# A two-layer attention kernel: the order of the lead-in transfers changed

**Profiler page.** The page is one execution under the profiler, slowest core; times in us unless marked ns, Lnnn a source line. Parts: engine busy times, 40 slices in busy tenths (PEclk is TensorE's granted clock), DMA queues, the critical chain, the costliest instruction groups (busy, mean ns, idle before and its releaser), DMA issues.

```text
span 640.9 us, 10539 instructions
## 1 busy us (share of the span) xinstructions
PE 501.3 (78%) x3333; PEld 319.8 (50%) x3333; DVE 390.7 (61%) x978; ACT 340.4 (53%) x658; POOL 256.1 (40%) x372
## 2 busy tenths in 40 slices
PE   2641796989979689988888799888888998865584
PEld 1310364566545457655555576555556654433273
DVE  1730475646556565685566766765775675644896
ACT  2521564656665575765565766556675665432220
POOL 3700253424435443444545533445453434751000
PEclk9955597979898988999898999999988999975885
DMA  8379989999999899999989999999999999600002
GB/s 214 93 206 272 373 321 334 351 335 334 355 361 346 312 331 362 347 348 385 337 299 355 370 352 335 363 380 355 329 373 336 352 338 379 254 1 1 0 1 65
DMA packets 78494, 185.16 MB, mean 289 GB/s; under 512 B 7192, under 2 KB 36376, under 8 KB 69976
## 3 DMA queue, kind: packets, MB, share of 16 engines
q1 hardware_dynamic: 76824, 183.01, 82.0%
q10 hardware_dynamic: 1520, 1.22, 0.6%
q0 software_dynamic: 96, 0.26, 0.4%
HBM read 90.09 MB, written 94.37 MB: 288 GB/s over the span
## 4 chain that ended last, share of the span: by engine, by line
PE 41%; DMA 18%; DVE 15%; ACT 8%; issue 7%; SPq 7%; POOL 3%; POOLq 0%; ACTq 0%; DVEq 0%
DMA windows<-work 16%; PE bank L1386 9%; PE bank L1322 7%; PE bank L1398 6%; PE bank L1376 4%; PE bank L1442 4%; PE bank L1468 3%; SPq L381 2%; ACT work L730 2%; DVE work L994 2%; PE bank L1354 2%; DVE xn L1094 2%; DVE work L974 2%; DVE arena L337 2%; DMA w_nat<-in_L_attn_Wv 1%
## 5 line engine op out<-in xcount | busy, mean ns | idle before, releaser
L564 POOL TENSOR_SCALAR work<-work,s_max 128x512 f32<-128x512 f32 x256 | 183.7, 718 | 264.0 <-DVE s_max L994 263.4
L744 ACT ACTIVATE arena<-bank 128x512 f32<-128x512 f32 x256 | 152.4, 607 | 102.0 <-PE bank L1386 101.6
L730 ACT ACTIVATE work<-bank 128x512 f32<-128x512 f32 x192 | 114.4, 598 | 120.6 <-DMA windows<-work 62.5
L1386 PE MATMUL bank<-small,work 128*128 128x128 f32 x1024 | 160.9, 281 | 4.0 <-POOL work L564 3.6
L1322 PE MATMUL bank<-rp_st,qv_st 72*128 72x128 bf16 (+2 forms) x768 | 123.3, 272 | 45.8 <-ACT work L730 33.3
L994 DVE CUSTOM_DVE_ANT_0 work<-bank,arena 128x512 f32<-128x512 f32 x172 | 117.6, 685 | 66.6 <-PE bank L1376 66.4
L1386 PEld LDWEIGHTS bank<-small,work 128*128 128x128 f32 x1024 | 132.3, 146 | 48.8 <-issue 20.8
L974 DVE COPY work<-bank 128x512 f32<-128x512 f32 x128 | 88.1, 689 | 74.6 <-PE bank L1322 73.8
L1322 PEld LDWEIGHTS bank<-rp_st,qv_st 72*128 72x128 bf16 x768 | 63.5, 105 | 113.8 <-ACT work L730 54.3
L1376 PE MATMUL bank<-k_st,qu_st 72*128 72x512 bf16 x256 | 101.5, 396 | 1.2 <-DVE s_max L994 1.2
L994 DVE CUSTOM_DVE_ANT_0 work<-bank,w_nat 128x512 f32<-128x512 f32 x84 | 57.4, 685 | 37.1 <-PE bank L1376 36.9
(11 more groups left out here) (189 smaller groups left out, 479.4 us busy)
## 6 DMA issues: line engine op xcount, KB each, us to landing
windows<-work SPq DMA_DIRECT2D x64, 1280.0 KB, 8.6
arena<-windows SPq DMA_DIRECT2D x43, 1024.0 KB, 9.5
w_nat<-windows SPq DMA_DIRECT2D x21, 1024.0 KB, 9.5
qv_st<-qv_parts SPq DMA_DIRECT2D x96, 48.0 KB
qu_st<-qu_parts SPq DMA_DIRECT2D x96, 48.0 KB
k_st<-k_parts SPq DMA_DIRECT2D x96, 48.0 KB
l_rows<-qkv_st SPq DMA_DIRECT2D x3, 768.0 KB, 11.3
work<-l_rows SPq DMA_DIRECT2D x1, 2304.0 KB, 11.9
```

The lines of the kernel that those rows point to most:

```text
L564: pool.tensor_scalar(s_sb[:, U % 4, :], s_sb[:, U % 4, :], -1.0, s_max[:, U % 8:U % 8 + 1], ALU.mult, ALU.add).then_inc(S["shifted"], 1)
L730: act.activation(raw_spot(g), raw_bank(g), ACT.Copy).then_inc(S["raw_act"], 1)
L744: act.activation(probT[:, n % 2, :, i * P:(i + 1) * P], B(2 + U % 2).rearrange("p (c q) -> p c q", c=TPB), ACT.Exp, scale=SCALE).then_inc( ...
L1386: ins = pe.transpose(B(2 + U % 2)[:, c * P:(c + 1) * P], s_sb[:, U % 4, c * P:(c + 1) * P], ident)
```

**Old kernel.**

| what | before |
|---|---|
| median of three runs | 648.37 us (646.35 to 651.25) |
| profiled execution: its own time | 642.69 us |
| profiled execution: span | 640.9 us |
| busy PE, DVE, ACT, POOL (share of the span) | 78%, 61%, 53%, 40% |
| moved by DMA | 185.16 MB, mean 289 GB/s |
| share of the chain that ended last: PE, DMA, DVE | 41%, 18%, 15% |

**Computes.**

```python
# L0: x is (4, 512, 128), H = 16, d_head = 8
xn = layernorm(x)
q, k, v = heads(xn @ Wq.T), heads(xn @ Wk.T), heads(xn @ Wv.T)
rp = (sin_rpe @ Wr.T).reshape(2 * Lq - 1, H, d_head).transpose(1, 0, 2)
AC = einsum('bhid,bhjd->bhij', q + u_bias, k)
BD = rel_shift(einsum('bhid,hjd->bhij', q + v_bias, rp))   # row i is shifted by i
s = softmax((AC + BD) / sqrt(d_head)) @ v
g = silu(ffn(xn, w_gate, w_up, w_down))                    # int weights
x = x + s * g
# L1: attention over the 4 batches (Wqkv, Wproj), gate from 8 experts (Wr, Wi, Wo)
```

**Modification.** Five transfers of weights and inputs that SyncE issues at the start (Wqkv, Wproj, Wr1, Wi, the last three batches of x) now wait until x of batch 0, Wr, Wq, Wk and Wv have landed. The three integer weights, issued by ScalarE, come after ScalarE's first copy. The position operands of heads 4 to 15, one load before, are two: heads 4 to 7, and heads 8 to 15, the latter issued in the loop over heads. The stores and loads of the first strips stand ahead of other transfers in SyncE's order.

```diff
-        ld_rp = [sem(f"ld_rp{i}") for i in range(2)]
+        ld_rp = [sem(f"ld_rp{i}") for i in range(3)]
@@ sync
             sp.dma_start(w_nat[:, WV, :], Wv).then_inc(in_w0, 16)
+            sp.wait_ge(in_x[0], 16)
+            sp.wait_ge(in_wr, 16)
+            sp.wait_ge(in_w0, 48)
             sp.dma_start(w_nat[:, WQKV:WQKV + 3, :], Wqkv...).then_inc(in_w1, 16)
...
             def load_rp(k, lo, hi):
-                sp.wait_ge(rp_out[k], 16 * SLOTS)
+                sp.wait_ge(rp_out[min(k, 1)], 16 * SLOTS)
...
             store_part(0)
             load_rp(0, 0, AHEAD)
             load_qv(0)
-            load_qv(1)
             store_part(1)
             store_part(2)
+            load_qv(1)
+            store_window(0)
+            load_quk(0)
             store_rp(1, AHEAD, H)
-            load_quk(0)
-            load_rp(1, AHEAD, H)
+            store_window(1)
+            load_rp(1, AHEAD, 2 * AHEAD)
+            load_window(0)
+            store_window(2)
+            load_qv(2)
+            load_window(1)
+            store_window(3)
+            load_qv(3)
             sp.dma_start(wo1, Wo.rearrange("e h d -> h e d")).then_inc(in_w1, 16)
-            for n in range(AHEAD):
-                if n >= 2:
-                    load_window(n - 2)
-                store_window(n)
-                if n % GROUP == 1:
-                    load_qv((n + 3) // GROUP)
             load_quk(1)
...
             for n in range(PAIRS):
                 b, at = l1_step(n)
+                if n == 1:
+                    load_rp(2, 2 * AHEAD, H)
@@ scalar
-            act.dma_start(w_int[:, 0:3, :], w_gate...).then_inc(in_wint, 16)
-            act.dma_start(w_int[:, 3:6, :], w_up...).then_inc(in_wint, 16)
-            act.dma_start(w_int[:, 6:9, :], w_down...).then_inc(in_wint, 16)
...
             act.wait_ge(S["turned_a"], 1)
             act.activation(wT_all[:, 0:L], B(0), ACT.Copy).then_inc(S["evac_a"], 1)
+            act.dma_start(w_int[:, 0:3, :], w_gate...).then_inc(in_wint, 16)
+            act.dma_start(w_int[:, 3:6, :], w_up...).then_inc(in_wint, 16)
+            act.dma_start(w_int[:, 6:9, :], w_down...).then_inc(in_wint, 16)
@@ tensor, raw()
-                    if n in (0, AHEAD):
+                    if n in (0, AHEAD, 2 * AHEAD):
                         pe.wait_ge(ld_rp[n // AHEAD], 48)
```

More of the change, by code:

```diff
@@ L640, in _ @@
             act.dma_start(ub_col[:, :], u_bias.rearrange("h (d o) -> (h d) o", o=1)).then_inc(in_bias, 16)
-            act.dma_start(w_int[:, 0:3, :], w_gate.rearrange("(k p) c -> p k c", p=P)).then_inc(in_wint, 16)
-            act.dma_start(w_int[:, 3:6, :], w_up.rearrange("(k p) c -> p k c", p=P)).then_inc(in_wint, 16)
-            act.dma_start(w_int[:, 6:9, :], w_down.rearrange("d (k h) -> d k h", k=3)).then_inc(in_wint, 16)
             def deviations_0(lo, hi):
@@ L684, in _ @@
             act.activation(wT_all[:, 0:L], B(0), ACT.Copy).then_inc(S["evac_a"], 1)
+            act.dma_start(w_int[:, 0:3, :], w_gate.rearrange("(k p) c -> p k c", p=P)).then_inc(in_wint, 16)
+            act.dma_start(w_int[:, 3:6, :], w_up.rearrange("(k p) c -> p k c", p=P)).then_inc(in_wint, 16)
+            act.dma_start(w_int[:, 6:9, :], w_down.rearrange("d (k h) -> d k h", k=3)).then_inc(in_wint, 16)
             act.wait_ge(S["init"], 3)
```

**After the run.** The kernel now needs 1.3% less time.

| what | before | after |
|---|---|---|
| median (12 runs each, taken side by side) | 649.81 us (646.35 to 654.92) | 642.39 us (636.49 to 649.76) |
| ratio | | 0.9867, 95% interval 0.9834 to 0.9899 |
| profiled execution: time / span | 642.69 / 640.9 us | 641.98 / 640.2 us |
| moved by DMA | 185.16 MB | 185.16 MB |

The change makes the kernel 1.33% faster, which is 8.6 us of 649.8 (6.6 to 10.8 by the interval). All ratios here are of fast runs, those within 1.5% of the fastest run of their kernel, which leaves out three of the 12 of after; by the medians of all runs the gain is 7.4 us. The runs of one kernel spread over 1 to 2%, so a single pair of traces is read here by its early stretch and not by its end.

A forecast was written before the change was run, and what follows sets the result against it. The prediction took the kernel to be bound by its transfers over most of its length. It summed 4.5 + 4.5 + 1.5 = 10.5 us, from 648.4 to about 638 us, 8 times in 10 between 629 and 646.

The forecast's parts named there:

- Only idle time before the steady stretch can be won, not TensorE's stand: First 60 us: only the DMA engines' idle time, about 17 us, can be won, not all of TensorE's idle time.
- TensorE's stand of 20.12 us: TensorE's wait during the first strip stores: most was to go with the strip first, only 4 to 5 us counted.
- The held weights: Opening transposes: with about a third of the bytes ahead, their last weight was to land 4 to 5 us earlier.
- the wait of 9.01 us: Opening: flight time of the last weight the transposes want, put down to 3.4 MB moved ahead of it in 16 us.
- The strip order: First strip stores ahead of position and query operands: 4 to 5 us of idle DMA time, plus 1 to 2 us after.
- idle share: DMA engines' idle part of TensorE's 20 us wait, when they were 79% and 89% busy: 4 to 5 us counted.
- smoother filling: After TensorE's 20 us wait at the first strips: a further gain of 1 to 2 us, entered as 1.5.
- the 16.19 us of the first strip store: Lead-in: the first strip stores' flight time, put down to position and query operands ahead of them.
- The postponed loads return in the full stretch: Loads put behind the first strips come back where DMA is full, so only 4 to 5 of 20 us count.
- The clock: TensorE's granted clock of 0.50 from 32 to 60 us may recover earlier, but buys little where transfers bind.
- The other side: Weights late for TensorE's weight transposes, late position operands stalling strips: about 656 us; slower by over 1% had chance 0.05.

**Why the prediction came out right, point by point.**

**The main cause.** The change moves transfers forward into the first 120 us, and the stretch behind is no slower for it. The kernel moves 185.16 MB; from 120 to 550 us, where the DMA engines are nearly full, it moves them at 345 GB/s (345 and 349 in two profiles of before). (The Trainium skill, DMA: Bandwidth & Descriptors, Specifications, gives a limit of about 358 GB/s of HBM traffic for one core. The 345 GB/s lie 4% under it, but from 100 to 120 us the traces show 375 GB/s before and 387 after, so here it is no ceiling.) So the time falls by what is moved earlier. In the first 120 us the changed kernel moved 285 GB/s x 120 us = 34.2 MB, the kernel before 31.4 and 31.9 MB in two profiles. 2.3 to 2.8 MB at 345 GB/s are 6.6 to 8.0 us, and the measured gain is 8.6 us (6.6 to 10.8). Both halves of the change carry it: with the weights held back alone the kernel gained 3.0 us (1.1 to 4.9), with the new strip order and the three pieces alone 5.8 us (3.4 to 8.3).

How far this account is shown: the bytes depend on where they are counted. By 140 us the changed kernel leads by 1.0 to 1.2 MB (2.8 to 3.6 us), by 300 us by 1.8 to 2.2 MB (5.1 to 6.2 us). Counted at 120 us against the mean of the two profiles of before, with the weights held back alone the lead is 1.1 MB, or 3.3 us, and 3.0 were measured; with the late piece loaded twice, less the 1.18 MB of the second load, it is 0.1 MB, or 0.3 us, and the gain was gone. With the new order alone it is only 0.6 MB, or 1.8 us, below the 5.8 measured and its interval (the medians of all runs give 3.9). So for the held weights trace and time agree; for the strip order the time shows a gain that its one trace does not account for.

**Only idle time before the steady stretch can be won, not TensorE's stand.** Right. The third strip came 21.9 us earlier, and 17.7 us of lead at its store were 10.3 two strips later and 5 to 6 at the strips 10 and 30. One step on the way was wrong: with the strip first, most of TensorE's stand of 20.12 us was to go, but it became stands of 3.34, 5.08 and 9.05 us, and 17.5 us of it are left. The forecast took no harm, as it counted only 4 to 5 of the 20 us.

**The held weights: 4 to 5 us.** The mechanism is right, the size by the measured value too large. The opening transposes start at 7.80 and not at 11.88 us, 4.1 us earlier, and the held transfers fill the stretch from 16 to 32 us, where the DMA share went from 0.34 to 0.62. With the weights held back alone the kernel gained 3.0 us, not 4.5, though the interval (1.1 to 4.9) reaches that; in its trace the first strip was 3.7 us earlier, and a lead of 3.2 us was there at strip 30. Of the two parts of the sum that were run alone, 4.5 and 6 us, this one was mis-sized by the ratios measured. The prediction set the wait of 9.01 us against the 3.4 MB of the whole 16 us; when the last weight landed, 2.2 MB had been moved in the kernel before, and 1.4 MB in the changed one.

**The strip order: 4 to 5 us of idle share and 1 to 2 us of smoother filling.** 6 us were forecast, and with the new order and the three pieces alone 5.8 us (3.4 to 8.3) were measured, 3.9 by the medians of all runs. But the yardstick was poor. Idle time was counted by the DMA share, which in the first 60 us rose only from 0.72 to 0.77, or 3 us. The bytes moved in them rose from 188 to 241 GB/s, or 3.2 MB, which is 9 us at the steady rate. Equal shares are not equal work: the stretch from 45 to 60 us moved 233 GB/s at a share of 0.89 in the kernel before, 242 at 0.94 with the position operands of heads 4 to 15 in one load again, and 327 at 0.96 in the changed kernel. The agreement of the number is in part luck. The prediction also put the 16.19 us of the first strip store down to position and query operands in flight ahead of it; 5.34 us of them were the issue of the store itself, which stood right behind that of the load of Wo.

**The postponed loads return in the full stretch.** Right, and they are not free. From 60 to 80 us the changed kernel moves 303 GB/s where the kernel before moved 362. Loading the late piece of the position operands a second time there cost some 9 us, the whole gain; part of that was SyncE standing for the first copy until 82 us. An extra copy of the same bytes with no wait on it cost some 7 us with a wide interval, and there too SyncE was held up: three of its next issues took 7.87 us, where the changed kernel's took 2.34. The first is clearly more than the 3.4 us that 1.18 MB take at 345 GB/s, for the second 3.4 us are at the edge of its interval; what those bytes cost by themselves was not settled.

**The late piece still pays.** With the position operands in two pieces, none of them in the loop, the gain was 5.6 us and not 8.6 (2.1 and 7.4 by the medians of all runs). The intervals overlap, so this leans to a gain and does not show it; in the trace TensorE stood 15.90 and not 9.05 us for the query operands of head 4, and the lead at strip 4 was 2.8 and not 10.3 us.

**The clock.** Right: TensorE's granted clock was 0.50, the lower of its two levels (1.2 GHz), from 32 to 60 us in both kernels; it was 0.55 before and 0.69 after from 60 to 80 us, and the steady stretch shows no gain from it (0.95 before, 0.94 after, from 120 to 560 us).

**The other side: weights and position operands come too late, and the kernel takes 656 us.** It did not come. TensorE waited 0.49 us for the integer weights ahead of its weight transposes, and in the trace of the changed kernel it never waited for the late position piece, issued at 68 us.

What stays open: in their single traces the held weights alone leave a lead of 3.2 us at strip 30, the new order alone none, and the whole change 6.1 us, while the times of the halves add up (3.0 + 5.8 against 8.6). Two executions of one kernel drifted apart by 5.5 us in the steady stretch, so single traces do not decide whether the halves help each other. Within the new order, the place of the strips, the third piece and the later place of the load of Wo were not all taken apart.

**What to carry to other kernels.**

Where a long stretch is bound by transfers, ask of a lead-in how many bytes it has moved by the time that stretch begins, not how long an engine stands: 2.3 to 2.8 MB more by 120 us are worth 6.6 to 8.0 us here, beside 8.6 measured, while of TensorE's stand of 20 us 17.5 were still there in the faster kernel. Count the bytes at more than one place, as the answer moved with it. Hold back what is not wanted yet so that it falls into idle transfer time. Putting what frees a buffer (the strip store) ahead of what is wanted later brought the third strip 21.9 us forward, of which 5 to 6 us lasted together with the held weights. Compare with a second profile of the same kernel before a difference of 1% in the late stretch is explained.

**What the runs showed that was not expected.**

The issue right behind the load of Wo (512 KB) is slow in all eight profiles, of seven kernels. SyncE's queue before, and then after:

```profile
44.66 0.46 SPq L440 DMA_DIRECT2D v_ext<-in_L_ffn_Wo  x1
45.22 5.34 SPq L416 DMA_DIRECT2D windows<-work  x1
```

```profile
55.04 0.79 SPq L451 DMA_DIRECT2D v_ext<-in_L_ffn_Wo  x1
55.87 6.33 SPq L408 DMA_DIRECT2D qu_st<-qu_parts  x1
```

The shortest issues of the same kinds in these lead-ins take 0.33 us, for a strip store as for a query operand; behind Wo they took 5.34 to 6.83 us. Wo is not the only place: with the position operands in two pieces, the issue of the fourth strip's store took 5.28 us with no load of Wo ahead of it, and an issue behind the extra copy stood as well. In the kernel before the one that stood was the first strip store, on the path; in the changed kernel it is the operands of heads 2 and 3. How much of the gain is this was not tried apart, nor why the issues stand.
